# Gated four-layer kernel: the first key fold placed in the wait for the last gate units, the norm of block 1 before the second attention, and its scores two blocks ahead

### Which function is being tuned?

```python
    # layer 0, feed-forward: h is quantised by ONE scale taken over the whole of h
    h = _act_fake_quant(jax.nn.silu(gate) * up, clip_down[0])
    return jnp.einsum('bsi,hi->bsh', h, _weight_fake_quant(w_down))

    # layer 1, attention of the text over the 64 context tokens, one head of 256
    q = texto @ Wq + bq
    k = imagen @ Wk + bk
    v = imagen @ Wv + bv
    scale = 1.0 / jnp.sqrt(jnp.asarray(texto.shape[-1], dtype=q.dtype))
    scores = jnp.einsum('bqd,bkd->bqk', q, k) * scale
    attn = jax.nn.softmax(scores, axis=-1)
    return jnp.einsum('bqk,bkd->bqd', attn, v)
...
    x = x + jnp.tanh(g_ffn[0]) * _L0_ffn_ref(_layernorm(x, axis=-1), ...)
    x = x + jnp.tanh(g_xattn[1]) * _L1_xattn_ref(_layernorm(x, axis=-1), ctx_1024, ctx_1024, ...)
```

### Which lines change?

1. **First key fold.** `fold1(2, 0)` on PE no longer stands after `weight_T` and `largest(1)`, but straight behind the gate loop, with a wait for all but the last two of DVE's gate units. The waits for all gate units stand behind it. On ACT the fold is taken before the move of the transposed Wq.
2. **Norm of block 1.** DVE norms block 1 before `norm_stats(straight[3])`; PE transposes it between `fold1(4, 1)` and `fold1(4, 2)`; ACT copies it before it takes `fold1(4, 2)`. Before, all three stood inside `attend1(2)` behind the first scores.
3. **Scores two ahead.** In stage 2 PE computes the scores of blocks 0 and 1 at once, and those of block u+2 behind the output product of block u. The scores of block 0 no longer wait for `fold1(4, 2)` to be taken. `prob`, `mx`, `sm` and `rsm` have a place for each block (`prob1`, `mx1`, `sm1`, `rsm1`).
4. **ACT and DVE in stage 2.** ACT computes the exponentials of block u+1 before the first pair of weight copies of block u instead of after it. DVE has a list of its own for stage 2, in which the norm for stage 3 stands before the `finish` of block 1.

Stage 4, which shares `attend1`, keeps its order. No work is added or left out.

```diff
@@ the PE list of attend1
-                pe.wait_ge(sh_taken, start_of("sh", stage) + PRE["sh"][stage])
-                pe.wait_ge(pt_moved, start_of("pt", stage))
-                scores(straight[0])
-                norm_T1(straight[0])
                 if stage == 4:
...
+                else:
+                    pe.wait_ge(pt_moved, start_of("pt", stage))
+                    scores(straight[0])
+                    pe.wait_ge(pt_moved, T1_fill(stage, 0) + 2)
+                    scores(straight[1])
                 for b in straight:
                     pe.wait_ge(exped[stage], b.u + 1)
                     n = fill1(stage, b.u, 0)
...
                     if b.u + 1 < NB:
-                        pe.wait_ge(pt_moved, T1_fill(stage, b.u) + 2)
-                        scores(straight[b.u + 1])
-                        norm_T1(straight[b.u + 1])
+                        if stage == 4:
+                            pe.wait_ge(pt_moved, T1_fill(stage, b.u) + 2)
+                            scores(straight[b.u + 1])
+                        norm_T1(stage, straight[b.u + 1])
...
+                    if stage == 2 and b.u + 2 < NB:
+                        pe.wait_ge(pt_moved, T1_fill(stage, b.u + 1) + 2)
+                        scores(straight[b.u + 2])
                     weights(b, (2, 3))
@@ the PE list of the seam
             pe.wait_ge(in_c, 16 * 9)
-            pe.wait_ge(gu_half, 4 + NB * len(BY_DVE))
-            pe.wait_ge(gu_out, 2 + NB * len(BY_POOL))
...
+            pe.wait_ge(gu_half, 4 + NB * len(BY_DVE) - 2)
+            fold1(2, 0, *w2)
+            pe.wait_ge(gu_half, 4 + NB * len(BY_DVE))
+            pe.wait_ge(gu_out, 2 + NB * len(BY_POOL))
             weight_T(n2, w1h[0])
             largest(1)
-            fold1(2, 0, *w2)
             fold1(2, 1, *w2)
             back(straight[0])
...
             fold1(4, 1, *w4)
+            norm_T1(2, straight[0])
             fold1(4, 2, *w4)
@@ ACT
                     if b.u + 1 < NB:
-                        norm_move1(straight[b.u + 1])
+                        norm_move1(stage, straight[b.u + 1])
+                        if stage == 2:
+                            exps(b.u + 1)
...
                     weights(b, (0, 1))
-                    if b.u + 1 < NB:
-                        exps(b.u + 1)
...
+            fold1(2, 0)
             move(n, n % 2, fold2.wT[0])
-            fold1(2, 0)
             h_integers(0)
...
             first_norm_move(start_of("pt", 2) - 2, (start_of("ln", 2) - 1) % 2)
+            norm_move1(2, straight[0])
             fold1(4, 2)
@@ DVE
                 if stage == 2:
                     start_routing()
...
+                    dve.wait_ge(sh_taken, start_of("sh", 2))
+                    shift(straight[0])
+                    norm1(stage, straight[1])
+                    shift(straight[1])
+                    norm1(stage, straight[2])
+                    finish(straight[0])
+                    shift(straight[2])
+                    norm1(stage, straight[3])
+                    finish(straight[1])
+                    shift(straight[3])
+                    finish(straight[2])
...
             back(straight[3])
+            norm1(2, straight[0])
             norm_stats(straight[3])
```

More of the change, by code:

```diff
@@ L203, in layers_kernel @@
         probT = work[:, 2048:3072]
+        prob1 = [work[:, i % 2 * 1024 + i // 2 * TB * C:i % 2 * 1024 + (i // 2 + 1) * TB * C] for i in range(NB)]
+        mx1, sm1, rsm1 = ([a[:, 0, i * TB:(i + 1) * TB] for i in range(NB)] for a in (mx, sm, rsm))
         BY_POOL, BY_DVE = (1, 4), (0, 2, 3, 5)
@@ L1015, in weight_T, with norm_T1 @@
                                       for k in range(KD) for e in range(KD)])
+            def norm_T1(stage, b):
+                pe.wait_ge(ln_done, b.fill("ln", stage)[0] + 1)
+                tile, n0 = xn_tiles(stage, b), T1_fill(stage, b.u)
+                for k in range(KD):
+                    transposes(n0 + k, (n0 + k) % 2,
+                               [((P, j * P, (j + 1) * P), tile(j)[:, k * P:(k + 1) * P]) for j in range(TB)])
             def attend1(stage):
@@ L1659, in fold_moves, with norm_move1 @@
                     a.then_inc(f_taken, 1)
+            def norm_move1(stage, b):
+                par, n0 = b.fill("ln", stage)[1], T1_fill(stage, b.u)
+                for k in range(KD):
+                    move(n0 + k, (n0 + k) % 2, xnT[:, par, k, :])
             def attend1(stage):
@@ L1680, in weights @@
                         act.copy(moved_T[g % 2], pt[n % 2][:, :]).then_inc(pt_moved, 1)
[L1682 to L1685 removed]
                 exps(0)
[L1688 removed]
                 if stage == 4:
+                    norm_move1(stage, straight[0])
                     fold_moves(12, 14)
```

66 lines of the change are left out of this document (31 added, 35 removed).

### Where does the old version spend its time?

How to read it: one execution, slowest core, us unless ns; L and a number is a source line. 1 busy time by engine, 2 the same in 40 slices (tenths; PEclk the granted TensorE clock), 3 DMA queues, 4 the chain that set the end, 5 groups by cost and what they waited for, 6 DMA issues and landing times.

```text
span 881.3 us, 14308 instructions
## 1 busy us (share of the span) xinstructions
PE 768.5 (87%) x4334; PEld 612.5 (70%) x4334; DVE 590.4 (67%) x1665; ACT 424.2 (48%) x1156; POOL 349.6 (40%) x314
## 2 busy tenths in 40 slices
PE   6689799987889788869998799979998988999996
PEld 5556687874356665649997687756787865499984
DVE  3676887775987675456763877787877666754425
ACT  2466579866844652124553454444343223244542
POOL 1107479931401357523455101244531432515450
PEclk9999899997989986889999999999999998999999
DMA  9607970060001001236534600001000140244328
GB/s 299 131 6 274 319 261 0 1 192 1 0 1 37 1 1 67 82 113 214 181 109 161 228 1 1 1 1 36 1 1 1 49 141 34 89 122 133 121 73 298
DMA packets 55608, 83.36 MB, mean 95 GB/s; under 512 B 14816, under 2 KB 44512, under 8 KB 55264
## 3 DMA queue, kind: packets, MB, share of 16 engines
q1 hardware_dynamic: 48624, 63.52, 22.8%
q0 software_dynamic: 6912, 18.95, 6.0%
HBM read 61.41 MB, written 37.95 MB: 113 GB/s over the span
## 4 chain that ended last, share of the span: by engine, by line
PE 52%; DVE 17%; ACT 10%; issue 6%; DVEq 4%; DMA 3%; another core or an unknown queue 3%; POOL 3%; SPq 1%; ACTq 0%; POOLq 0%
PE sh L819 15%; PE ob L819 12%; PE pt L781 6%; PE ob L1255 4%; PE sh L1255 3%; PE pt L819 3%; ACT work L1499 2%; POOL xg L678 2%; DMA work<-xg 2%; DVE stats L1940 2%; DVE x L2416 2%; PE ob L1406 2%; PE pt L1247 1%; DVEq L2412 1%
## 5 line engine op out<-in xcount | busy, mean ns | idle before, releaser
L819 PE MATMUL ob<-area,work 128*128 128x256 f32 x512 | 119.3, 387 | 5.8 <-ACT work L1476 5.8
L819 PEld LDWEIGHTS ob<-area,work 128*128 128x128 f32 x512 | 98.8, 194 | 23.3 <-issue 9.3
L687 POOL DMA_INDIRECT yt<-xn,work x72 | 69.2, 962 | 107.2 <-ACT xn L1791 85.3
L596 POOL TENSOR_TENSOR rstd<-var,minush 128x4 f32<-128x4 f32 (+1 forms) x29 | 31.2, 1078 | 198.1 <-DVE var L1947 180.3
L1499 ACT ACTIVATE work<-work,mx 128x64 f32<-128x64 f32 x256 | 85.2, 335 | 28.4 <-DVE mx L2077 28.4
L678 POOL DMA_INDIRECT xg<-area,dest x64 | 66.9, 1046 | 50.8 <-DVE dest L2393 33.3
L781 PE MATMUL pt<-ident,work 128*128 128x128 f32 (+1 forms) x292 | 42.1, 284 | 23.3 <-issue 5.5
L781 PEld LDWEIGHTS pt<-ident,work 128*128 128x128 f32 (+1 forms) x292 | 33.6, 142 | 31.8 <-issue 18.0
L819 PE MATMUL ob<-area 128*128 128x256 f32 (+1 forms) x152 | 44.4, 451 | 12.6 <-DVE x L1997 5.3
L819 PEld LDWEIGHTS ob<-area 128*128 128x128 f32 (+1 forms) x152 | 32.2, 217 | 24.2 <-issue 11.4
L1476 ACT COPY work<-pt 128x512 f32<-128x512 f32 (+1 forms) x76 | 41.0, 580 | 15.8 <-PE pt L781 15.8
(11 more groups left out here) (360 smaller groups left out, 1959.1 us busy)
## 6 DMA issues: line engine op xcount, KB each, us to landing
work<-xg SPq DMA_DIRECT2D x80, 129.0 KB, 2.0
area<-in_L_ffn_w SPq DMA_DIRECT2D x4, 2048.0 KB, 10.3
area<-yt SPq DMA_DIRECT2D x16, 512.0 KB, 6.7
area<-in_L_xattn_Wq SPq DMA_DIRECT2D x2, 1024.0 KB, 10.0
x<-in_x SPq DMA_DIRECT2D x1, 2048.0 KB, 14.7
area<-in_L_xattn_Wo SPq DMA_DIRECT2D x2, 1024.0 KB, 14.5
area<-in_L_xattn_Wkv SPq DMA_DIRECT2D x2, 1024.0 KB
out<-x SPq DMA_DIRECT2D x4, 512.0 KB, 3.8
```

Of the source, the lines that this page charges most:

```text
L596: pool.tensor_tensor(rstd[:, n], var[:, n], minush[:, n], ALU.pow).then_inc(given, 1)
L687: pool.indirect_dma_start(yt[:, :], bass.IndirectOffsetOnAxis(ap=back_to[:, 2 * i + q:2 * i + q + 1], axis=0), ypair[i][:, q * D:(q + 1) * ...
L819: mm = pe.matmul(o, a, b, start=(k == 0), stop=(k == len(lhs) - 1))
```

### How fast was the old version?

| what | value |
|---|---|
| median of 3 runs | 868.22 us (868.13 to 873.37) |
| span of the profiled execution | 881.3 us |
| mean granted TensorE clock in it | 0.945 |
| PE busy | 768.5 us (87%) |
| DVE busy | 590.4 us (67%) |
| ACT busy | 424.2 us (48%) |
| POOL busy | 349.6 us (40%) |

### Did it help?

The edit saved 1.1% of the run time.

The changed kernel was timed at 860.51 us (median of 4 runs, 857.94 to 863.84) beside 869.51 us for the kernel before (4 runs, 868.13 to 873.37): a ratio of 0.989, with a 95% interval of 0.985 to 0.993. The forecast was 862.7 with a range of 857 to 867. A second, longer measurement (12 runs) gave 862.69 us and a ratio of 0.993 (0.990 to 0.996). Both medians lie inside the range. The change gains some 0.7 to 1.1%: both intervals exclude no gain, but executions of one kernel lie further apart than that (10.7 us in 31 runs of the kernel before, whose median was 870.30).

The account below looks back on a forecast made before the run. It took the chain of waits to bound the kernel: PE from 246.22 to 283.45 us, then stage 2's ring through two `pt` buffers. 1.7 - 0.1 + 4.0 = 5.6 us of span, 5.5 timed: 868.2 - 5.5 = 862.7, range 857 to 867.

Parts of the forecast that it names:

- The first key fold: Seam: PE does the fold early, in 1.86 us; `back` starts at 252.2 to 252.5, not 254.16, gain 1.7 us.
- the wait between 244.7 and 245.7 stays: Seam, PE: the reason given for taking 252.5 us as the start of `back`, from 252.2 to 252.5.
- The fear at the bottom of the bounds: Seam: PE, idle from 249.8 to 252.2, might lose its clock; `back` could cost 1.4 us more, lower bound 0.3.
- The norm on the path: Before the last fold: block 1's norm transposes add 1.09 us, a removed wait for ACT saves 0.95; net +0.1.
- scores two ahead: Stage 2, booked with earlier exponentials: first scores to logits 31.5 us in place of 35.55, gain 4.0 us.
- Stage 2: First output product 7.7 us behind first scores, turns of 9.1 us, first scores to logits 31.5 us.
- The earlier exponentials: Stage 2, ACT: exponentials no longer count in the 9.1 us from one output product to the next.
- DVE's stand of some 3 us: Stage 2: DVE waits for POOL's rstd from 296.6 to 299.8 us, at no cost.
- the first rival: Behind the logits: PE's clock stays up, 5.9 us more gain, total time 856.8 us; chance 0.15.
- Fewer waits in the turns: Stage 2: the argument for PE's clock staying up behind the logits, which was priced at 5.9 us.
- The lead is spent: Stage 2: turns of about 10 us as ACT waits for PE, gain only 2.9 us, time 865.4; chance 0.24.
- the clock falls in stage 2: Stage 2: PE's many short waits drop its clock for 17 us, +7 us, time 869.7; chance 0.06.

Follow-up runs that it names:

- norm_in_stage2: Changed kernel with the norm of block 1 put back behind the first scores on DVE, PE and ACT; 866.45 us, ratio 0.996 to the kernel before.
- one_ahead: Changed kernel with PE's scores one block ahead, as before the change, early norm kept; 856.74 us (2 runs), ratio 0.985 to the kernel before.
- scores_last: Changed kernel with the scores of block u+2 behind the last two weight pieces on PE; 862.21 us, ratio 0.993 to the kernel before.
- exps_late: Changed kernel with ACT's exponentials of block u+1 back behind the first weight pieces; 861.16 us, ratio 0.991 to the kernel before.
- late_and_last: Changed kernel with exponentials behind the first weight pieces and scores behind the last two; 857.09 us, again 857.57 us; ratios 0.985 and 0.987 to the kernel before.
- seam_only: Kernel before with only the early key fold and its place on ACT; 865.68 us (12 runs), ratio 0.995 to the kernel before.
- warm: Changed kernel with eleven throw-away products on PE around the logits, in the last turn of stage 2; 855.45 us, ratio 0.986 to the kernel before.

### Why was the prediction right, point by point?

**The first key fold: right, at the better end.** It was put at 240.6 to 242.5 behind a gate loop that ended at 240.54, taking 1.86 us: it took 1.89. Of the two ends for `back`, 11.7 us behind the gate loop without a fall of the clock and 12.0 with one, I took 12.0; it is 11.63, since in nine of eleven traces with the early fold the clock does not fall there. ACT's cast starts 8.82 us behind the gate loop, 8.86 expected. The gain is 1.9 us, not 1.7. The step that was off is "the wait between 244.7 and 245.7 stays": the waits stay (1.75 and 1.07 us) but the fold breaks the long one. The two executions in which the clock did fall show 12.05 and 12.06, as worked out. The fear at the bottom of the bounds, that PE idle for 2.4 us ahead of `back` loses its clock, did not come: PE waited 2.51 us, and `back` took 3.52 us for 24 records, 3.46 in the earlier trace rows.

**The norm on the path: right in kind, low in worth.** Forecast +0.1, measured -0.23 (+0.90 for the transposes and -1.13 for the wait, where 1.09 and 0.95 were booked). That it costs nothing is shown; DVE ends `fold_values` at 277.6, 0.15 us before PE's first scores, not 0.6, and still nothing waits for it. What the prediction did not see is what the move is for. It booked the norm as a price of 1.09 against a wait of 0.95 and booked the gain of stage 2 under "scores two ahead"; `norm_in_stage2` shows that with two ahead and without the early norm stage 2 is 6.2 us longer than as changed, and 2.1 longer than before. With the early norm, two ahead is worth 0.85 us over one ahead (`one_ahead`). The parts are not terms of a sum, and the larger share of stage 2's gain, 3.28 of 4.13 us, is not that of the scores. My expectation for `norm_in_stage2` (31.8 to 33.5 us) failed on the same step; it added the waits of DVE and left out that the exponentials' transposes stand behind them in PE's list, and the 6.8 us of slow clock behind the wait of 2.39 us.

**Stage 2: right to 0.1 us.** First output product 7.80 us behind the scores (7.7 forecast, though the terms as listed add up to 7.8), turns 9.08 and 9.07 (9.1), from the third output product to the logits 5.47 (5.6), in all 31.42 (31.5). The reason given for the 9.1, that the scores stand between ACT's second and third pieces, is confirmed by `scores_last`: moved behind the pieces they give turns of 8.13. The earlier exponentials, which the prediction counted as leaving the ring, are no cause: `exps_late` has the same 7.80 and 9.08. DVE's stand of some 3 us is there (3.15 us, up to 294.71) and cost nothing, as forecast. The trace puts it down to PE's transposes, but POOL's rstd ended at 294.68: which of the two it waited for isn't shown.

**The sum and the clock behind the logits.** The fixed parts give 6.3 us where 5.6 were forecast: those two terms, 0.2 and 0.3, and 0.1 of stage 2. The timed gain by the ratios was 9.6 us in one measurement (5.8 to 13.3 by its interval) and 6.4 in the other (3.8 to 8.8). That 862.69 falls on the forecast 862.7 is luck: the forecast starts from a median of three runs, 868.22, and 31 runs gave 870.30, from which the same sum would have come to 864.8. What goes beyond 6.3 is the first rival, come true in part. It priced a clock that stays up at 5.9 us; the logits to the experts took 68.18 and 64.68 us before, and 62.67 and 60.75 after. Its limit, POOL's sends, is what the trace shows: in every changed kernel but `scores_last` they run almost back to back, in 40.6 to 41.1 us. But its reason is not borne out. "Fewer waits in the turns" would have given `scores_last` a good clock, and it has the worst; `late_and_last`, with as few, has 3.4 + 3.4 twice; and `seam_only` has as much of it as the changed kernel, with the old turns. The Trainium skill (page "TensorE: Matmul & The Clock Gate", section "What's actually happening") says that the throttled state is the default and activity releases it. `warm` agrees, in that more work around the logits kept the clock at 1.00 for 12.6 us; but in the changed kernel PE was busy for 10.05 of 10.20 us and the clock stayed at 0.50, so a busy PE in the profile is no sign of release. What decides between 3.4, 10.2, 17.1 and 20.5 us is open: two executions of one program gave 10.2 and 3.4 + 3.4. A shift by 1.9 us (`seam_only`) goes with a change from 17.1 to 10.2, but with one trace of it, and before in both its traces at 17.1, that is an observation and no cause shown. Another one, which no run tests: where the fall began 1.9 to 2.6 us behind the start of the logits, its first piece was 3.4 us long, where it began 2.7 to 3.0 us behind, 10.2, and at 3.2 us, 17.1; the three pieces that began 0.7 to 1.1 us behind follow no order (6.8, 13.7, 20.5).

**The other rivals.** "The lead is spent" (turns of 10 us) and "the clock falls in stage 2" did not come in the changed kernel. The second did come in `norm_in_stage2`, behind such a wait as it named: 6.8 us of slow clock from 286.2 us.

### What carries over to other kernels?

An edit whose parts depend on each other is not to be priced part by part: for each moved piece ask what stands behind it in the same engine's list, and price the edit once with and once without it. When a ring between two engines through a pair of buffers is the bound, put the piece of work that needs neither buffer (here the scores) where the other engine has a backlog of two copies, and not between its pieces: that was worth 1.9 us of 31 here, and 3.1 with the exponentials moved back as well. And where some us of half clock follow a place with small products and waits, try a handful of products that nobody reads there; here they cost 0.24 and 0.34 us and kept the clock up in both traces, though only one of the two kernels was timed faster than its twin.

### What did the runs show that I had not expected?

- The same instructions in the same order, on the same kernel, had 10.2 us of half clock behind the logits in one execution and 3.4 + 3.4 in another, with 1.9 us more or less up to the experts. Together with what follows, 12 executions of one kernel span 7 to 8 us, and 31 of the kernel before 10.7 (1.2%).
- Eight-column products, 16 records in 1.92 us at full clock with waits of 0.92 and 0.62 us ahead, are followed by a fall of the clock 2.6 us behind their start in the changed kernel; with a 128-column product ahead of each group of four, and seven ahead of them all, it did not fall for 12.6 us.
- A DMA of 129 KB whose median from issue to landing was 2.5 us took 10.6 us when it was issued behind two 1 MB weight loads of the same queue (the two issues at 387.99 and 388.43 us, the rows landed at 400.2), and TensorE waited 1.38 us for it. In `warm` the longest such load took 7.6 us, and TensorE did not wait. The Trainium skill (page "DMA: Bandwidth & Descriptors", section "Queues, rings and completion order") says that descriptors on one SDMA engine's ring are consumed in order, which fits; no run here moved the loads to another queue.
